# Moving the top-k ranking of one image into the next image's dense part, with packed one-hots

## What was changed

- `masks`, `choose`, `places` and `scale_parts` of an image leave the max part of the round in which it is `kl` and go to the dense part of the round before, at groups 12, 17 and 20. Their four small products go to groups 14 and 18 and write the score banks `PS` in place of `PD`.
- `steps`, `bone` and the low parts of the ranks (`arb`, now bf16) leave `PG` for the contiguous tiles `ST` and `moments`. `RH` stays in `PG`, but is written with the row index h innermost.
- One-hots are made for ten rows at a time (11 batches), with two rows side by side as the innermost elements and all operands bf16; the batches stand at search steps 2 to 5, three at a time, and the list is read at step 6 (before: two at a time at steps 2 to 6, read at 7).
- Row stores 2, 3 and 4 are issued by ScalarE at dense groups 1, 8 and 15 (before by SyncE, between the loads).
- `values()` stands ahead of the two `split()`s; `dense(0)` stands ahead of `turn_heads(3)`; the attention's places in the dense part move by one group; TensorE's wait for all copied rows moves from the start of a round to the first tap.

```diff
-AR = 11
+AR = 10
-        RH = RHf.rearrange("p h (j b) -> p h j b", b=6)
-        steps = PG[:, :, 16:20].bitcast(BF16).rearrange("p h m -> p m h")
-        bone = PG[:, :, 20:23].bitcast(BF16)
+        RH = RHf.rearrange("p h (j b) -> p j b h", b=6)
+        spare = ST[:, :, :].rearrange("p h s -> p (h s)")
+        steps = spare[:, 0:7 * H // 2].bitcast(BF16).rearrange("p (m h) -> p m h", m=7)
+        arb = spare[:, 7 * H // 2:4 * H].bitcast(BF16)
+        bone = moments[:, :, :].rearrange("p a h -> p (a h)").bitcast(BF16).rearrange("p (b h) -> p b h", b=6)
+        iota = sb("iota", [H, 128, 2], BF16)
...
-        MASK_AT, ROOT_AT, EQ_AT, CHOOSE_AT, SEL_AT, RANK_AT, CONV_AT, SPLIT_AT = 3, 1, 5, 14, 17, 20, 5, 22
+        MASK_AT, EQ_AT, CHOOSE_AT, SEL_AT, RANK_AT = 12, 14, 17, 18, 20
-        LIST_AT = {16 + 5 * i: 2 * i for i in range(NA // 2)}
+        LIST_AT = {17: (0, 3), 22: (3, 6), 27: (6, 9), 32: (9, NA)}
-        TURN1_AT, WO_AT, TURN2_AT, QK_AT, V_AT, TURN3_AT, H_AT, W2_AT, TURN4_AT, LG_AT = 0, 1, 3, 4, 6, 7, 9, 11, 19, 21
+        TURN1_AT, WO_AT, TURN2_AT, QK_AT, V_AT, TURN3_AT, H_AT, W2_AT, TURN4_AT, LG_AT = 1, 2, 4, 5, 7, 8, 10, 12, 20, 22
+        STORE_AT = {1: 2, 8: 3, 15: 4}
...
-                    store_rows(kd, 1)
-                    store_rows(kd, 2)
+                    store_rows(sp, "sp_held", kd, 1)
                 for g in range(XRING, GROUPS):
-                    if kd is not None and g == XRING + 8:
-                        store_rows(kd, 3)
-                    if kd is not None and g == XRING + 15:
-                        store_rows(kd, 4)
...
                 for g in range(GROUPS):
+                    if kd is not None and g in STORE_AT:
+                        store_rows(act, "act_held", kd, STORE_AT[g])
...
                 def list_values():
-                    step(v.tensor_scalar(RH[:, :, 0, :], bone, K[0:H, C_W:C_W + 1], None, ALU.mult))
-                    step(v.tensor_tensor(RH[:, :, 1, :], bone, bc(K[0:H, C_HROW:C_HROW + H], [H, H, 6], 2), ALU.mult))
+                    step(v.tensor_scalar(RH[:, 0, :, :], bone[:, :, :], K[0:H, C_W:C_W + 1], None, ALU.mult))
+                    step(v.tensor_tensor(RH[:, 1, :, :], bone[:, :, :], bc(K[0:H, C_HROW:C_HROW + H], [H, 6, H], 1), ALU.mult))
                     for j in range(3):
-                        step(v.tensor_tensor(RH[:, :, 2 + j, :], bone, bc(sp3[:, j, :], [H, H, 6], 2), ALU.mult))
+                        step(v.tensor_tensor(RH[:, 2 + j, :, :], bone[:, :, :], bc(sp3[:, j, :], [H, 6, H], 1), ALU.mult))
...
-                        v.tensor_tensor(aoh[b % 2], bc(K[0:H, C_IOTA:C_IOTA + 128], [H, AR, 128], 1),
-                                        bc(ar[:, b * AR:(b + 1) * AR], [H, AR, 128], 2), ALU.is_equal
+                        v.tensor_tensor(aoh[b % 2].rearrange("p n (q a) -> p n q a", a=2), bc(iota[:, :, :], [H, 128, AR // 2, 2], 2),
+                                        bc(arb[:, b * AR:(b + 1) * AR].rearrange("p (q a) -> p q a", a=2), [H, 128, AR // 2, 2], 1),
+                                        ALU.is_equal
...
-                    if kl is not None and n == MASK_AT:
-                        masks()
-                    if kl is not None and n == SPLIT_AT:
-                        scale_parts()
-                    if kl is not None and n == CHOOSE_AT:
-                        choose()
-                    if kl is not None and n == RANK_AT:
-                        places()
...
-                        if 2 <= i < 2 + NA // 2:
-                            one_hots(2 * (i - 2), 2 * (i - 2) + 2)
-                        if i == 2 + NA // 2:
+                        if 2 <= i < 6:
+                            one_hots(3 * (i - 2), min(3 * (i - 2) + 3, NA))
+                        if i == 6:
                             read_list()
...
                     if kl is not None and g == 0:
                         tokens()
+                    if kd is not None and g == MASK_AT:
+                        masks()
+                    if kd is not None and g == CHOOSE_AT:
+                        choose()
+                    if kd is not None and g == RANK_AT:
+                        places()
+                        scale_parts()
...
                     if kl is not None and g == V_AT + 1:
+                        values()
                         split(0, QP)
                         split(1, KP)
-                        values()
...
-                            ins = t.matmul(PO[0][:, 0:30], aoh[b % 2][:, i, :], RHf[:, h, :], start=(h == 0), stop=(h == H - 1))
+                            ins = t.matmul(PO[0][:, 0:30], aoh[b % 2][:, :, i], RHf[:, h, :], start=(h == 0), stop=(h == H - 1))
...
-                if kd is not None:
-                    pe.wait_ge(S["xt_copied"], at(kd, GROUPS, GROUPS))
-                    pe.wait_ge(S["pg_copied"], at(kd, GROUPS, GROUPS))
...
-                    if kl is not None and n == EQ_AT:
-                        ranks(1, eqx, H + 1)
-                    if kl is not None and n == SEL_AT:
-                        ranks(2, sel, H)
+                    if kd is not None and n == CONV_AT:
+                        pe.wait_ge(S["pg_copied"], at(kd, GROUPS, GROUPS))
...
+                    dense(0)
+                if ka is not None:
                     turn_heads(3)
...
+                for g in range(1, GROUPS):
+                    if kd is not None and g == EQ_AT:
...
+                        ranks(0, eqx, H + 1)
+                    if kd is not None and g == SEL_AT:
+                        if ka is not None:
+                            pe.wait_ge(S["u_var"], at(ka, 3, 2))
+                        ranks(1, sel, H)
```

More of the change, by code:

```diff
@@ L176, in token_phase @@
         ST = sb("ST", [H, H, 6])
-        mean, var, r, imp, s, t0, t1, A1, Bn, gsc, gt, sel, ar = [
-            sb(n, [H, H]) for n in ("mean", "var", "r", "imp", "s", "t0", "t1", "A1", "Bn", "gsc", "gt", "sel", "ar")]
+        imp, s, t0, t1, A1, Bn, gsc, gt, sel, ar = [
+            sb(n, [H, H]) for n in ("imp", "s", "t0", "t1", "A1", "Bn", "gsc", "gt", "sel", "ar")]
+        moments = sb("moments", [H, 3, H])
+        mean, var, r = [moments[:, i, :] for i in range(3)]
         negt = sb("negt", [128, E])
@@ L198, in token_phase @@
         RHf = PG[:, :, 0:15].bitcast(BF16)
-        RH = RHf.rearrange("p h (j b) -> p h j b", b=6)
-        steps = PG[:, :, 16:20].bitcast(BF16).rearrange("p h m -> p m h")
-        bone = PG[:, :, 20:23].bitcast(BF16)
+        RH = RHf.rearrange("p h (j b) -> p j b h", b=6)
[4 more added lines that the diff above has]
+        iota = sb("iota", [H, 128, 2], BF16)
         amem = sb("amem", [128, 1536])
-        aoh = [amem[0:H, 768 * i:768 * i + 64 * AR].bitcast(BF16).rearrange("p (a n) -> p a n", a=AR) for i in range(2)]
+        aoh = [amem[0:H, 768 * i:768 * i + 64 * AR].bitcast(BF16).rearrange("p (n a) -> p n a", a=AR) for i in range(2)]
         HT = [amem[:, 768 * i:768 * (i + 1)].rearrange("p (a n) -> p a n", a=2) for i in range(2)]
@@ L235, in token_phase @@
         PO = [outer["psum"][2 + i] for i in range(2)]
+        ranked = [[PS[1 - which][0:H, i, 0:H + 1] for i in range(2)] for which in range(2)]
         def halves(ps):
@@ L293, in token_phase @@
         TAP_LIST = [(i, j) for i in TAP_ORDER for j in range(TAPS)]
-        MASK_AT, ROOT_AT, EQ_AT, CHOOSE_AT, SEL_AT, RANK_AT, CONV_AT, SPLIT_AT = 3, 1, 5, 14, 17, 20, 5, 22
-        IMP_AT, HALF_AT, FACTOR_AT, TURN_MAX_AT = 26, 28, 31, 2
+        ROOT_AT, CONV_AT, IMP_AT, HALF_AT, FACTOR_AT, TURN_MAX_AT = 1, 4, 26, 28, 31, 2
+        MASK_AT, EQ_AT, CHOOSE_AT, SEL_AT, RANK_AT = 12, 14, 17, 18, 20
         TAPS_IN_SLOT = 3
@@ L298, in token_phase, with store_rows @@
         SEARCH_AT = {3 + 5 * i: i for i in range(SEARCH)}
-        LIST_AT = {16 + 5 * i: 2 * i for i in range(NA // 2)}
+        LIST_AT = {17: (0, 3), 22: (3, 6), 27: (6, 9), 32: (9, NA)}
         ROWS_IN_EXP = 28
         REST = ROWS_IN_MAX + ROWS_IN_EXP
-        TURN1_AT, WO_AT, TURN2_AT, QK_AT, V_AT, TURN3_AT, H_AT, W2_AT, TURN4_AT, LG_AT = 0, 1, 3, 4, 6, 7, 9, 11, 19, 21
+        TURN1_AT, WO_AT, TURN2_AT, QK_AT, V_AT, TURN3_AT, H_AT, W2_AT, TURN4_AT, LG_AT = 1, 2, 4, 5, 7, 8, 10, 12, 20, 22
+        STORE_AT = {1: 2, 8: 3, 15: 4}
+        def store_rows(eng, held, k, b):
+            eng.wait_ge(S["y_rows"], at(k, 5, b + 1))
+            hold(eng, outer[held])
+            eng.dma_start(current[bass.ds((number(k) & 1) * NPIX + b * BR * H, BR * H), :].rearrange(
+                "(h w) c -> w h c", w=H), XT[:, b * BR:(b + 1) * BR, :]).then_inc(y_stored[b], 16)
         block = ctx.enter_context(nc.Block())
@@ L349, in copy_rows @@
                              ).then_inc(S["table_stored"], 16)
[L351 to L355, removed]
             def store_gate(k, b):
@@ L370, in one @@
                 if kd is not None:
-                    store_rows(kd, 0)
+                    store_rows(sp, "sp_held", kd, 0)
                     for b in range(5):
```

(72 more changed lines are left out.)

## The computation

```python
y = conv_general_dilated(x, conv_w, rhs_dilation=(5, 5), padding=15)    # 7 x 7 taps, one map, x normalized over channels
imp = sigmoid(gelu(batch_norm(y)))
xs = x * imp
_, idx = top_k(imp[:, 0].reshape(B, -1), 768)
idx = sort(idx)
tokens = take(xs, idx) + make_pos(H * H, C)[idx]
q, k, v = heads(tokens @ w_qkv.T + b_qkv)                               # 8 heads of 16
o = softmax(q @ k.T / 4) @ v
t1 = layernorm(tokens + o @ w_o.T + b_o)
t2 = layernorm(t1 + relu(t1 @ w1.T + b1) @ w2.T + b2)
xf = xs.at[idx].set(t2)
x = x + xf
x = x + expert_ffn(layernorm(x))         # 64 experts, 8 pixels each: "picks", a later phase of the kernel
```

## Where the time went without the edit

| | |
|---|---|
| median of three runs | 9913.39 us (9910.83 to 9917.16) |
| profiled execution, its own time | 9914.41 us |
| span of that execution | 9912.8 us |
| TensorE / VectorE / ScalarE / GpSimd busy | 7008.8 / 6472.1 / 4955.3 / 2140.3 us |
| mean granted TensorE clock | 0.755 |

### Profiler output for the unedited kernel

How to read it: one execution, slowest core, us unless ns; L and a number is a source line. 1 busy time by engine, 2 the same in 40 slices (tenths; PEclk the granted TensorE clock), 3 DMA queues, 4 the chain that set the end, 5 groups by cost and what they waited for, 6 DMA issues and landing times. The chain is left out here.

```text
span 9912.8 us, 151378 instructions
## 1 busy us (share of the span) xinstructions
PE 7008.8 (71%) x44262; PEld 4586.5 (46%) x44262; DVE 6472.1 (65%) x14711; ACT 4955.3 (50%) x9025; POOL 2140.3 (22%) x2069
## 2 busy tenths in 40 slices
PE   4677777777777777777777777777766447666666
PEld 4344444444444444444444444444423336565665
DVE  5777777777777777677777777777765882333332
ACT  5455555554555555555555445555535881233333
POOL 2222222222222222222222222222220121322221
PEclk8687787777777778777778777777777665776775
DMA  5444444444444444444444444444433655687778
GB/s 155 122 117 114 115 124 122 119 130 120 110 113 119 119 110 110 118 114 122 120 124 120 130 114 110 115 120 117 105 82 119 198 173 150 236 316 301 300 304 314
DMA packets 1243728, 1472.33 MB, mean 149 GB/s; under 512 B 483227, under 2 KB 1044638, under 8 KB 1238710
## 3 DMA queue, kind: packets, MB, share of 16 engines
q1 hardware_dynamic: 1107894, 1057.52, 36.0%
q0 software_dynamic: 77360, 205.50, 9.5%
q10 hardware_dynamic: 57680, 199.59, 5.2%
HBM read 872.39 MB, written 793.38 MB: 168 GB/s over the span
## 5 line engine op out<-in xcount | busy, mean ns | idle before, releaser
L869 DVE TENSOR_REDUCE mx<-pair 128x1 f32<-128x768 f32 x1536 | 1417.0, 953 | 337.1 <-PE pair L1057 233.2
L499 ACT ACTIVATE XT<-XT,Bn,A 110x128 f32<-110x128 f32 x3520 | 1502.0, 490 | 124.4 <-issue 83.0
L547 ACT ACTIVATE pmem<-pair 128x768 f32<-128x768 f32 x1536 | 1222.0, 814 | 635.7 <-PE pair L1089 562.0
L1057 PE MATMUL pair<-kmem,qmem 96*128 96x384 bf16 x3072 | 1097.6, 456 | 618.3 <-DVE mx L869 483.6
L640 DVE BATCH_NORM_STATS2 ST<-XT 110x6 f32<-110x128 f32 x3520 | 748.4, 280 | 959.9 <-ACT XT L482 926.7
L950 PE MATMUL bank<-WGc,XR 128*110 128x113 f32 x7040 | 1260.7, 283 | 0.0
L949 PE MATMUL bank<-K,XR 128*110 128x128 f32 x3520 | 1067.1, 303 | 256.0 <-DMA XR<-in_x 207.8
L950 PEld LDWEIGHTS bank<-WGc,XR 128*110 128x110 f32 x7040 | 1162.0, 200 | 13.4 <-issue 13.4
L482 ACT ACTIVATE XT<-bank 110x512 f32<-110x512 f32 (+1 forms) x896 | 529.2, 591 | 1125.3 <-PE bank L950 1122.8
L1649 ACT ACTIVATE OT<-bank 128x440 f32<-128x440 f32 x704 | 508.7, 768 | 1018.2 <-PE bank L1761 831.5
L1761 PE MATMUL bank<-K,FT 110*128 110x110 f32 x3520 | 597.0, 337 | 471.2 <-DMA FT<-table 318.8
(11 more groups left out here) (277 smaller groups left out, 11434.5 us busy)
## 6 DMA issues: line engine op xcount, KB each, us to landing
current<-XT SPq DMA_DIRECT2D x160, 1210.0 KB
table<-current SPq DMA_DIRECT2D x32, 6050.0 KB, 22.3
FT<-table SPq DMA_DIRECT2D x352, 550.0 KB
out<-OT ACTq DMA_DIRECT2D x352, 550.0 KB, 7.9
XR<-in_x SPq DMA_DIRECT2D x864, 220.0 KB, 3.7
GR<-glog SPq DMA_DIRECT2D x384, 256.0 KB, 6.7
glog<-PG SPq DMA_DIRECT2D x160, 605.0 KB
parts<-pmem POOLq DMA_DIRECT2D x64, 576.0 KB, 7.5
```

The lines of the kernel that those rows point to most:

```text
L499: ins = a_.activation(XT[:, h, :], XT[:, h, :], ACT.Identity, bias=Bn[:, h:h + 1], scale=A1[:, h:h + 1])
L547: a_.activation(PR[n % 4][:, :, :], halves(PS[n % 2]), ACT.Exp).then_inc(S["exp_done"], 1)
L869: v.tensor_reduce(mx[:, n:n + 1], halves(PS[n % 2]), AX.XY, ALU.max).then_inc(S["max_read"], 1)
L1057: ins = t.matmul(PS[n % 2][:, a, 0:HALF], QS[0:KROWS, h, q * 128:(q + 1) * 128], KS[0:KROWS, h, a * HALF:(a + 1) * HALF], start=True, stop ...
```

## A guess before measuring

VectorE was taken to bound most of the max part and lead in the exp part. Terms of -6.5, -5, -3, +3 and -1.5 gave -13 us a round, taken as 10, thirty times: 9913 to 9613 us, range 9420 to 9800.

## Timing with the edit

Run time went up by 2.1%.

The changed kernel takes 10129.03 us (median of 8 runs, 10116.61 to 10136.97); the kernel before, run beside it, 9916.02 us (8 runs). The ratio is 1.0212, 95% interval 1.0201 to 1.0223: slower by 213 us, outside the range that was given.

A forecast was written before the change was run, and what follows sets the result against it.

The forecast's parts named there:

- strongest way to a slower kernel: RH writes hold up counts, one-hots do not double, masks and ranks land badly: 14 us on, 10 off; 10030 us; slower 0.09.
- two other conditions: One-hots do not double their rate; masks and ranks land in the bounded end of the dense part.
- the exp part comes out about 1.5 us shorter: Exp part: one-hots 8 us, not 16, steps and one-bands 5.5 less, RH writes 12 more; about 1.5 us shorter a round.
- VectorE leads in the exp part: Exp part: VectorE leads, since TensorE waits 10.8 us for its counts.
- 6.5 us were counted: Max part: about 9 us of VectorE work and 2.5 of small products leave, part hidden behind the convolution; 6.5 us off.
- V first: Dense part: hidden-layer product waits 6.7 us for V behind the splits; writing V first takes 5 us off.
- earlier list, first group and loads: Dense part: earlier list, earlier first dense group and loads not queued behind row stores give perhaps 3 us.
- masks and ranks: Dense part: masks and ranks now stand there, partly in VectorE's idle stretch; 3 us back on.
- The rate of the one-hots: Exp part: at twice the rate of 1.15 ns an element, eleven batches of 1280 elements take 8 us, not 16.

## Looking back

### Why the prediction was wrong, and what the runs showed

**The main cause of the 213 us is the order of five small writes.** The change lets VectorE write the list's operand with the row index innermost: two-byte elements that land 452 bytes apart. The five writes take 15.1 us a round, where twelve bytes at a time took 3.6 us. They stand in one piece ahead of a search count in the exp part (the part of a round in which score products go through ScalarE's exp and VectorE searches the threshold and builds the list). TensorE waits 11.3 us for that count, and the score products and ScalarE's exps wait behind it. With only that order put back, the five writes take 6.3 us and the changed kernel 9863.94 us, 265 us less and 0.45% faster than the kernel before. With only that order brought into the kernel before, it takes 10314.18 us, 4.1% slower.

**The writes themselves were priced nearly right.** The forecast took 4.9 ns an element from a write of the same kind that the kernel already had, and said 3.2 us each and 12 us more; the four two-tensor writes measured 3.5 to 3.6 us, the one with a scalar 1.8 us, 11.5 us more in all. The forecast even named them in its strongest way to a slower kernel, at 10030 us: 12 us in one block ahead of the counts. That it comes near the measured 10129 us is in part luck, since its two other conditions did not come true: the one-hots did double their rate, and the dense part got shorter.

**What failed is the step "the exp part comes out about 1.5 us shorter".** It added up VectorE's busy time: 12 us more for the writes, 8 less for the one-hots, 5.5 less for the steps and bands. As a sum of busy time that held: in the rounds that begin between 3000 and 5600 us, VectorE's busy time in the exp part went from 53.4 to 52.6 us on average. But the part itself grew by 20.5 us (65.8 to 86.3), because the terms do not stand in one place. The 12 us come first, while TensorE stands still; the 7 us saved on one-hots come later, and there VectorE had a new reason to wait, so the saving shortened nothing. Under the sum lay the premise that VectorE leads in the exp part, so that its busy time sets the part's length, and that is what did not hold: with the write order put back and the one-hots two to a step, VectorE was busy for 44.4 us there, 9.0 us less than in the kernel before, and the part was 2.5 us longer (68.3 against 65.8).

**The new wait was not in the forecast at all.** One-hots are now made three to a search step on two buffers. The third waits until TensorE has used the first, and TensorE reaches that only at its own place between score products: 14.5 us a round, in three waits of about 5 us, where there was none. The count for the next step stands behind it. With the one-hots two to a step this wait fell to 1.9 us and the exp part from 86.3 to 77.0 us; with the write order also put back, to 68.3 us. So order and pacing cost 9.5 and 9.3 us of the 20.5, and add up; 2.5 us are left, which no run took apart. The rows point at the list products, which now read the one-hots with a stride: weight load and product take 157 and 209 ns on average, before 98 and 178; 110 products a round at 31 ns more are, as an estimate, 3.4 us of TensorE.

**Half of the longer exp part shows as TensorE's own busy time, most of it by a lower granted clock.** Averages of the exp part, from each trace's rounds that begin between 3000 and 5600 us:

| kernel | granted clock | TensorE busy, us |
|---|---|---|
| before | 0.84 | 53.0 |
| changed | 0.73 | 63.6 |
| changed, write order put back | 0.75 | 63.5 |
| changed, one-hots two to a step | 0.78 | 58.1 |
| changed, both | 0.82 | 57.4 |
| before, with the scattered writes | 0.77 | 56.0 |

So in the changed kernel the block of writes costs the part idle time alone, while of the 9.3 us of the pacing some 5.5 go with TensorE's busy time at the lower clock. The forecast had no term for the clock.

**The pacing was nevertheless a good trade against two to a step, the order was not.** Three to a step lets the list be read at search step 6. With two to a step it is read at step 8, the gathered tokens come late, and the dense part grows from 90.8 to 102.5 us. Net, the early list gains 36 us in the changed kernel and 61 us where the write order is put back (10165.29 against 10129.03, 9925.45 against 9863.94).

**The max part was forecast well.** Masks, ranks and choices left it: 6.5 us were counted, 5.3 measured (67.1 to 61.8). The mask compare had been slow for its place: 1646 ns there beside GpSimd's multiplies of about 1551 ns, 264 ns in the dense part for the same 110 elements. The trace of the kernel before bears out that GpSimd holds it up: in 30 of the 32 images both mask compares run among these multiplies and take 1.6 us each; in the other two the first compare has no multiply beside it when it starts, and they take 182 to 276 ns, as in the last image:

```profile
7268.70 0.27 DVE L714 TENSOR_SCALAR eqx<-imp,thr 110x110 f32<-110x110 f32 x1
7268.89 0.27 DVE L715 TENSOR_SCALAR gt<-imp,thr 110x110 f32<-110x110 f32 x1
```

**The dense part was forecast well too, though not each term of it.** The sum was -5 us (V first -5, earlier list, first group and loads -3, masks and ranks +3); measured -7.3 (98.1 to 90.8). V ahead of the splits gave, alone in the kernel before, 154 us or 7.2 us of the dense part. Stores on ScalarE's queue gave 87 us (with them back on SyncE the changed kernel took 10216.49 us), 4.2 us of the dense part in the changed kernel. Since those two come to 11.4 us and only 7.3 are seen, the rest of what was moved there costs about 4 us net, a difference of different kernels and not a measurement. A good part of what is freed meets the loads: TensorE waits 11.5 us for rows of x in one place, 5.0 us before in the corresponding round, with the DMA engines full (share 1.0, of which GpSimd's queue, with the copies of the heads, has 0.72). With the row stores back on SyncE one round still shows 11.4 us, so the queue of the stores does not set it.

**The rate of the one-hots nearly doubled, as the forecast took it.** 1280 elements take 820 ns, 0.64 ns each, against 1617 ns for 1408, 1.15 ns each (eleven batches 9.0 us, forecast 8). The Trainium skill, in "VectorE: DVE Perf Modes", section "What auto-detection actually checks", says that the two-elements-a-cycle mode wants every tensor 16-bit with step one; the before had fp32 inputs, the changed one has pairs of bf16 innermost in all three, and the trace agrees. By the same rule the RH writes, whose output step is not one, stay at one element a cycle, which by an estimate would be about the 841 ns that the same writes took in the kernel before. They measured 3520 ns, four times that, and the measurement decides.

### What to carry to other kernels

Price a layout by its innermost write, not only by its reads: look in the trace for a write of the same element size and stride, and multiply. Then put the added time and the saved time on a line in order of their places. Here a block of writes ahead of a count that three engines wait for was paid in full and more: 8.8 us taken off it (15.1 to 6.3) were worth 9.5 us of the part in the changed kernel, 11.6 us added to it cost 13.6 us in the kernel before. The 7 us saved on one-hots brought nothing that the part's length shows, since VectorE was not always the engine waited for. And count the buffers: three one-hots on two buffers, between two fixed places of the consumer, made producer and consumer wait for each other, though the earlier result was worth it.

### What the runs showed of the hardware that was not expected

- Two-byte writes 452 bytes apart cost 5.3 to 5.4 ns an element in a two-tensor operation (3520 to 3580 ns for 660) even with contiguous inputs (and no more with the band tile read 452 bytes apart too, 3549 to 3552 ns), and 2.7 ns in a tensor-scalar operation (1787 ns for 660).
- Strided two-byte reads are not free either. With the output in runs of six and the band tile read 220 bytes apart, the two-tensor operation took 1378 to 1389 ns for 660 elements, against 841 ns where it was read in runs of six; the tensor-scalar one took 852 against 391 ns. The reduction of the steps went from 675 to 1161 ns when their tile was laid out with h innermost.
- An idle stretch of TensorE can be paid twice, as time and as clock, but not each time. In the 12 us in which TensorE worked 0.74 us the granted clock went to 0.50, its lower level, and in the 18 us after it stood at 0.52 to 0.66. With the scattered writes alone in the kernel before, the exp part grew by 13.6 us for 11.6 us of writes, and its clock fell from 0.84 to 0.77. In the changed kernel the same writes left the clock nearly as it was (0.75 without them, 0.73 with them): what keeps it low there with either order goes largely with the pacing of the one-hots (0.82 with both put back), and no run took that further apart. The weighted-value products show it, with 622 ns on average over the run in the changed kernel, 623 with the write order put back, 582 with the one-hots two to a step, and 562 before.
